# Message passing on a graph: gathering one tile's source rows by columns in every other pair of groups

### What is the reference?

```python
msg_in = jnp.concatenate([nodes[row], nodes[col], edge_features], axis=-1)
messages = relu(msg_in @ mW1 + mb1) @ mW2 + mb2
aggregated = jax.ops.segment_sum(messages, col, num_segments=12500)
upd_in = jnp.concatenate([nodes, aggregated], axis=-1)
y = relu(upd_in @ uW1 + ub1) @ uW2 + ub2
out = layernorm(nodes + y)
```

### What was edited?

Only every other pair from 11 on (11, 13, ..., 207) builds its eighth tile without GpSimd; in the other pairs GpSimd gathers all eight. The second tiles are gone. In a pair with columns SyncE copies 28 rows (their addresses set up six at a time before the DMAs), ScalarE copies 52 columns, 28 of them a step earlier than the other 24, and VectorE copies 48 in two halves.

```diff
+COL_STEP = 2
-COL_ROWS = 12
-COL_ACT = 60
-COL_LOAD = 20
-COL_DVE = 28
+COL_ROWS = 28
+COL_ACT = 52
+COL_LOAD = 28
+COL_DVE = 24
+ROW_GROUP = 6
...
         def has_cols(p):
-            return COL_FROM <= p < PAIRS
+            return COL_FROM <= p < PAIRS and (p - COL_FROM) % COL_STEP == 0
...
         def gathers_of(p):
-            return rows_of(p) if is_last(p) else PT - has_cols(p) - is_two(p)
+            return rows_of(p) if is_last(p) else PT - has_cols(p)
...
         def has_rows(p):
-            return COL_FROM <= p < LAST_PAIR
+            return has_cols(p) and p < LAST_PAIR
...
-                for n, reg in enumerate(load_regs(sp, p, 0, COL_ROWS)):
-                    src = sp.snap(reg, donate=True, min_val=0, max_val=N - 1)
-                    sp.dma_start(gath[n:n + 1, k, COL_TILE * H:PW], table_src[bass.ds(src, 1), :]).then_inc(rows_in[k], 16)
+                regs = load_regs(sp, p, 0, COL_ROWS)
+                for first in range(0, COL_ROWS, ROW_GROUP):
+                    of = [table_src[bass.ds(sp.snap(reg, donate=True, min_val=0, max_val=N - 1), 1), :] for reg in regs[first:first + ROW_GROUP]]
+                    for row in of:
+                        sp.lower_ap_dma(row)
+                    for n, row in enumerate(of):
+                        sp.dma_start(gath[first + n:first + n + 1, k, COL_TILE * H:PW], row).then_inc(rows_in[k], 16)
...
                 if has_cols(p + 2):
-                    if p + 2 == COL_FROM:
-                        first_regs(p + 2)
-                    held = act_regs.pop() + load_regs(act, p + 2, COL_ROWS + COL_LOAD, COL_LOAD)
-                    copy_batch(act, nc.scalar.copy, to, COL_ROWS, held)
-                    for start in range(COL_ROWS + 2 * COL_LOAD, DVE_FROM, COL_LOAD):
-                        done = copy_batch(act, nc.scalar.copy, to, start, load_regs(act, p + 2, start, COL_LOAD))
-                    done.then_inc(cols_act, 1)
-                if p >= TWO_FIRST - TWO_EVERY - 1 and p % 2 == 0 and two_for(p):
-                    copy_two(act, nc.scalar.copy, p, 0, two_act)
-                if p + 2 >= COL_FROM and has_cols(p + 3):
+                    start = COL_ROWS + COL_LOAD
+                    copy_batch(act, nc.scalar.copy, to, start, load_regs(act, p + 2, start, DVE_FROM - start)).then_inc(cols_act, 1)
+                if has_cols(p + 3):
                     first_regs(p + 3)
+                    copy_batch(act, nc.scalar.copy, (k + 3) % SLOTS, COL_ROWS, act_regs.pop()).then_inc(cols_act, 1)
```

More of the change, by code:

```diff
@@ L96 @@
 COL_MADE = 6
[L97 to L103, removed]
+TAB = (PAIRS + 2) // 2
 LAST_ROWS = TILES - 1
@@ L108 @@
 SUM_ROWS = -(-(N + P) // P) * P
-assert TWO_FIRST - TWO_EVERY - 1 >= COL_FROM - 2 and TWO_FIRST % TWO_EVERY == TWO_AT and TWO_AT % 2 == 0 and TWO_EVERY * TWO_PART == P
-assert RAW + SLOTS < COL_FROM <= EARLY and COL_MADE + 4 < COL_FROM < SLOTS * LAG
+assert RAW + SLOTS < COL_FROM <= EARLY and (LAST_PAIR - COL_FROM) % COL_STEP == 0 and COL_MADE + 4 < COL_FROM < SLOTS * LAG
 assert SLOTS < RAW < 2 * SLOTS and sorted(ZEROS_ACT + ZEROS_DVE) == list(range(-(-(XN + 1) // XL)))
@@ L154, in gnn_kernel @@
         col_x = sb("col_x", [D, SLOTS, P])
-        two_x = sb("two_x", [D, 2, P])
         root = sb("root", [P, 1])
@@ L260, in gnn_kernel @@
         cols_listed = sem("cols_listed")
-        two_act = sem("two_act")
-        two_dve = sem("two_dve")
         cols_turned = sem("cols_turned")
@@ L479, in has_rows, with first_rows @@
         def has_rows(p):
-            return COL_FROM <= p < LAST_PAIR
+            return has_cols(p) and p < LAST_PAIR
+        def first_rows(p):
+            return has_rows(p) and not has_rows(p - SLOTS)
         def rows_got(p):
@@ L656, in load_rows @@
                 sp.wait_ge(hsum_made, p - SLOTS + 1)
-                if not has_rows(p - SLOTS):
-                    sp.wait_ge(gath_zero, p - COL_FROM + 1)
+                if first_rows(p):
+                    sp.wait_ge(gath_zero, sum(first_rows(q) for q in range(COL_FROM, p + 1)))
                 let(sp)
-                for n, reg in enumerate(load_regs(sp, p, 0, COL_ROWS)):
-                    src = sp.snap(reg, donate=True, min_val=0, max_val=N - 1)
-                    sp.dma_start(gath[n:n + 1, k, COL_TILE * H:PW], table_src[bass.ds(src, 1), :]).then_inc(rows_in[k], 16)
+                regs = load_regs(sp, p, 0, COL_ROWS)
[5 more added lines that the diff above has]
+                        sp.dma_start(gath[first + n:first + n + 1, k, COL_TILE * H:PW], row).then_inc(rows_in[k], 16)
             sp.wait_ge(consts, 1)
@@ L869, in pre @@
                     by_cols = has_cols(p) and (j == col_tile(p) or j == TILES and is_last(p))
-                    two = is_two(p) and j == TWO_TILE
                     mm = nc.tensor.matmul(to[0:m, j * H:(j + 1) * H], lhs[:, k, j * P:j * P + m], rhs[:, k, :], start=True,
[L872 to L876, removed]
+                                          stop=not by_cols)
                     if by_cols:
@@ L880, in pre @@
                         if j == col_tile(p):
-                            pe.wait_ge(cols_act, col_batches(p) + is_last(p))
+                            pe.wait_ge(cols_act, 2 * col_batches(p) + is_last(p))
                             pe.wait_ge(cols_dve, 2 * col_batches(p))
@@ L906, in step @@
                 if it * SLOTS + k == COL_MADE + 1:
-                    pe.wait_ge(cols_listed, 4)
+                    pe.wait_ge(cols_listed, 2)
                     for half in range(2):
@@ L1247, in add_gathered @@
                     dve.wait_ge(last_made, len(LAST_TILES))
[L1248 to L1253, removed]
+                at = slice(0, rows_of(p) * H)
                 nc.vector.tensor_tensor(hid[:, k, at], ps_pre[k % 2][:, at], gath[:, k, at], ALU.add).then_inc(hsum_made, 1)
-                if COL_FROM <= p + SLOTS < COL_FROM + SLOTS:
+                if first_rows(p + SLOTS):
                     dve.wait_ge(hsum_made, p + 1)
@@ L1296, in step @@
                     dve.wait_ge(idx_last_in, 16)
[L1297 to L1301, removed]
+                    for at_f, at_i in ((slice(0, LAST_PAIR), slice(COL_TILE, LAST_PAIR * PT, PT)),
+                                       (slice(LAST_PAIR, 2 * TAB), slice(LAST_PAIR * PT + LAST_ROWS, LAST_PAIR * PT + LAST_ROWS + 2 * TAB - LAST_PAIR))):
                         nc.vector.tensor_copy(col_f[:, at_f], idx_all[:, at_i]).then_inc(cols_listed, 1)
@@ L1325, in step @@
                     copy_batch(dve, nc.vector.tensor_copy, to, DVE_FROM, held).then_inc(cols_dve, 1)
-                if p >= TWO_FIRST - TWO_EVERY - 1 and p % 2 == 1 and two_for(p):
-                    copy_two(dve, nc.vector.tensor_copy, p, P // 2, two_dve)
             def tail(i):
```

### Where does the old version spend its time?

How to read it: one execution, slowest core, us unless ns; L and a number is a source line. 1 busy time by engine, 2 the same in 40 slices (tenths; PEclk the granted TensorE clock), 3 DMA queues, 4 the chain that set the end, 5 groups by cost and what they waited for, 6 DMA issues and landing times.

```text
span 1902.4 us, 63311 instructions
## 1 busy us (share of the span) xinstructions
PE 1437.5 (76%) x8842; PEld 1337.4 (70%) x8842; DVE 1581.8 (83%) x13232; ACT 1543.3 (81%) x13345; POOL 1372.0 (72%) x1465
## 2 busy tenths in 40 slices
PE   6787776877777777877777787777777777777888
PEld 6676766766766776766776676676676766777777
DVE  5568888888888888888888888888888888888884
ACT  3258888888888888888888888888888888888884
POOL 7767777777777777777777777767777777777760
PEclk8897788778778778778877877878877878877775
DMA  9744444444444444444444444443444444444430
GB/s 225 197 120 122 124 117 123 115 125 118 115 114 125 116 118 122 116 122 116 124 117 118 121 113 120 119 112 112 126 114 113 119 119 113 126 116 116 125 107 7
DMA packets 123451, 228.54 MB, mean 120 GB/s; under 512 B 50894, under 2 KB 72425, under 8 KB 122575
## 3 DMA queue, kind: packets, MB, share of 16 engines
q1 hardware_dynamic: 68342, 125.25, 22.6%
q0 software_dynamic: 46432, 93.61, 19.7%
q10 hardware_dynamic: 8254, 5.59, 1.2%
HBM read 214.65 MB, written 9.60 MB: 118 GB/s over the span
## 4 chain that ended last, share of the span: by engine, by line
ACT 52%; DVE 12%; issue 11%; PE 9%; ACTq 9%; DVEq 4%; DMA 2%; SPq 1%
ACT col_x L512 42%; ACTq L494 7%; DVE col_x L512 7%; PE ps_sum L897 4%; ACT hid L1061 4%; DVEq L494 3%; ACT two_x L449 3%; PE ps_pre L871 3%; DVE lhs L1228 2%; ACT rhs L1023 1%; DVE hid L1254 1%; DMA table_src<-gath 1%; ACTq L510 1%; ACT sq L1115 1%; DVE xdeg L1280 1%
## 5 line engine op out<-in xcount | busy, mean ns | idle before, releaser
L756 POOL DMA_INDIRECT gath<-table_src,idx_all x1403 | 1324.3, 944 | 464.0 <-issue 418.5
L512 ACT COPY col_x<-xdeg 64x1 f32 x11840 | 1136.9, 187 | 116.9 <-issue 116.2
L897 PE MATMUL ps_sum<-onehot,hid 128*128 128x96 f32 x3322 | 584.3, 349 | 419.9 <-ACT rhs L1023 414.1
L897 PEld LDWEIGHTS ps_sum<-onehot,hid 128*128 128x128 f32 x3322 | 549.2, 258 | 459.6 <-issue 456.9
L512 DVE COPY col_x<-xdeg 64x1 f32 x11044 | 711.6, 135 | 142.3 <-issue 132.4
L871 PE MATMUL ps_pre<-rhs,lhs 128*128 128x128 f32 x3226 | 508.5, 323 | 10.9 <-DVE lhs L1228 8.3
L871 PEld LDWEIGHTS ps_pre<-rhs,lhs 128*128 128x128 f32 x3226 | 488.1, 239 | 14.6 <-DVE lhs L1228 10.0
L1228 DVE TENSOR_SCALAR_CACHE_REDUCE lhs<-lhs,place 96x1024 f32<-96x1024 int32 x208 | 262.8, 1263 | 56.8 <-PE ps_sum L804 35.9
L1254 DVE TENSOR_TENSOR hid<-ps_pre,gath 128x1024 f32<-128x1024 f32 x202 | 243.0, 1203 | 11.3 <-ACTq L1056 5.8
L1061 ACT ACTIVATE hid<-hid 128x1024 f32<-128x1024 f32 x202 | 211.8, 1048 | 11.8 <-DVE hid L1254 4.7
L1220 DVE TENSOR_TENSOR onehot<-ps_iota,dst_rel 128x768 f32<-128x768 f32 (+1 forms) x209 | 196.7, 942 | 0.1
(11 more groups left out here) (120 smaller groups left out, 630.9 us busy)
## 6 DMA issues: line engine op xcount, KB each, us to landing
lhs<-in_dst_dram SPq DMA_DIRECT2D x207, 384.0 KB
gath<-table_src SPq DMA_DIRECT2D x2352, 0.5 KB
lhs<-in_edgeT_dram SPq DMA_DIRECT2D x207, 128.0 KB
gath<-table_src,idx_all POOLq DMA_INDIRECT x1403
table_src<-gath SPq DMA_DIRECT2D x12, 512.0 KB, 8.4
xwin<-in_xT_dram SPq DMA_DIRECT2D x208, 24.0 KB
out_dram<-yout ACTq DMA_DIRECT2D x48, 64.0 KB, 2.3
xdeg<-in_xT_dram ACTq DMA_DIRECT2D x4, 512.0 KB, 11.7
```

The costliest lines, as they stand in the source:

```text
L512: ins = copy(col_x[:, k, start + n + j:start + n + j + 1], col)
L756: pool.indirect_dma_start(gath[0:m, k, j * H:(j + 1) * H], None, table_src, src_by_tile(p, j, m)).then_inc(gathered[k], 16)
L897: nc.tensor.matmul(bank[:, 0:WIN], hid[0:m, k, j * H:(j + 1) * H], hot(k, j, m), start=(j == 0), stop=(m == TAIL or j == PT - 1))
```

### What were the times without the change?

| what | value |
| --- | --- |
| median of 3 runs | 1892.63 us (1892.47 to 1901.72) |
| profiled execution's own time | 1904.17 us |
| its span | 1902.4 us |
| TensorE busy | 1437.5 us (76%) |
| VectorE busy | 1581.8 us (83%) |
| ScalarE busy | 1543.3 us (81%) |
| GpSimd busy | 1372.0 us (72%) |
| chain that ended last, largest shares | ScalarE 52%, VectorE 12%, issue 11%, TensorE 9% |

### Faster or slower?

The edit cost 4.8% of the run time.

The kernel after took 1987.54 us (median of 10 runs, 1985.5 to 1989.15) against 1892.89 us before (10 runs, 1891.36 to 1904.56): 1.0485 times as long, 95% interval 1.0465 to 1.0505. The profiled execution after had a span of 1985.7 us and took 1987.47 us, at its median; that of before had taken 1904.17 us, 11 us above its own. So the two traces differ by 83.3 us, the medians by 94.7 us. The kernel before mostly takes either about 1892 us or about 1903 us from one execution to the next, so against its seven runs beside the experiments (median 1902.51 us) the loss is 85 us.

What follows compares the result with a forecast made beforehand. GpSimd's gathers were taken to bound the kernel: 1513 x 1.25 us from 65 us end about 1956 us; with 32 us and few us of start-up waits, span 1990 us, less the profiled excess about 1982 us, range 1965 to 2010.

Steps and rivals of the forecast that it cites:

- GpSimd is full: GpSimd's gathers: 1403 at 1.25 us each need 1754 of 1787 us, leaving only some 35 us of real waits.
- 110 gathers more end no earlier than about 1956 us: GpSimd: 1513 gathers x 1.25 us = 1891 us from 65 us on, so the last cannot end before about 1956 us.
- Part of it comes back at the end: After the last gather: the last full add, 18 us behind it before, would follow within a few us.
- The 32 us: End of the kernel: from the start of the last full add to the end of the span, 32 us.
- 28 rows in every other pair fit on SyncE: SyncE: 28 rows take about 11 us, at 4.81 us for 12, within two pairs of some 18.8 us.
- The step from the profiled span to the median: Whole kernel: profiled execution before lay 11 us above its median, so the 1990 us span leaves about 1982 us.
- The way to the other side: GpSimd's gaps are contention; pitch falls towards 0.94 us, ScalarE and VectorE set the pace, near 1840 us; faster 0.03.

### Why was the prediction right?

The main cause of the slowdown is the number of gathers that GpSimd has to start, 1513 instead of 1403, at 1.248 us each: 137 us, of which 29 us went into waits that GpSimd had before and 25 us came back at the end. Two runs show it. The kernel after with 98 of the gathers left out took 1865.2 us instead of 1987.5 us, 122.3 us or 1.248 us a gather, with all the new column work in place. The kernel before with 98 useless gathers added took 1968.3 us, 65.8 us more than the 1902.5 us measured for it alongside, with all the old column work in place; there the same two savings, 29 and 27 us, make the difference from 122 us.

- **GpSimd is full although its busy share is only 72% and the chain of waits names ScalarE.** Held, with about 35 us of waits left, as predicted. The step was to count the 0.30 us between gathers as part of each, since the pitch (from one start to the next) was 1.25 us already at 65 us, ahead of any column copy. Across the kernels before and after and the three variants VectorE was busy between 57% and 83% of the span, ScalarE between 42% and 81%, and a gather took 944 ns in each; from 600 to 1600 us, four of the five started 801 or 802, and only the kernel before, which at times waited for a free buffer, fewer (782). The Trainium skill, "Perfetto Trace Analysis", section 'What "DMA-bound" means', says that a DMA-bound kernel can be bound by the engine that issues, whose track is then solid DMA slices while descriptors are made. The trace agrees in the main, with one difference: here the slices stand 0.30 us apart, so the track looks 76% full. The 16 DMA engines, which the section names as the other candidate, were busy 44% of that stretch. What the chain said of ScalarE was not wrong either: the kernel after with 98 gathers left out, so with half the column copies and only 12 gathers more than the kernel before, took 37 us less than that kernel beside it.
- **110 gathers more end no earlier than about 1956 us.** Held: 1960.6 us. Of the added 137 us, 29 were paid out of waits that GpSimd had before (about 35 us, now 6); the prediction had put those at 35 us and expected a few to stay.
- **Part of it comes back at the end, since the consumers no longer trail.** Held: 50.1 us after the last gather became 25.1. The 32 us that were taken from the last full add to the end turned out as 27.2 (1958.55 to 1985.7). With the old column copies and 98 gathers more it came back as well (23.4 us after the last gather), so it hangs on GpSimd setting the pace and not on lighter consumers.
- **28 rows in every other pair fit on SyncE.** Held at this pace: 28 DMAs took 10.0 us (about 11 were expected) of the 18.7 us that 15 gathers need for two pairs. They are not far from counting: with 196 gathers fewer than the kernel after, SyncE's queue had 65% of the chain.
- **The step from the profiled span to the median was mis-sized.** The prediction took 11 us off its 1990 us because the profiled execution before lay that far above its median, and said 1982; written out, the sum gives 1979, and no term stands for the other 3 us. The span was 1985.7 us, 4 us below 1990, but the kernel after showed no such distance (1987.47 us profiled, 1987.54 us median), and its ten runs spread over 3.7 us where those of before spread over 13.2. So the errors partly cancelled, and that the number came within 6 us is in part luck.
- **The way to the other side, a pitch that falls when VectorE and ScalarE are relieved, did not come.** The pitch stayed at 1.248 us. The Trainium skill, "SBUF — State Buffer", section "SBUF: two separate sides", says that VectorE's fp32 copies from SBUF to SBUF can lock GpSimd out of the port through which it writes descriptors. No run here shows that for these copies of one element a partition: with 11,044 of them or with 4,780, a gather took 944 ns, and in the kernel before with 98 gathers more, which has the 11,044, no gap called issue was longer than 0.3 us (the kernel before has some of up to 1.4 us; they went with the copies still there).

### What carries over to other kernels?

Judge how full an issuing engine is by its pitch times its count against the stretch in which it works, not by its busy share: 1403 x 1.25 us filled 98% of the 1787 us between first and last gather, while the page said 72%. The chain of waits names one of several engines that are nearly level; before work is moved off the named one, ask which engine takes it and how much slack that one has, which was about 35 us here for 137 us of new work. Where an engine is suspected, leave some of its instructions out of the new kernel and add useless copies of them to the old one. The price of one shows where the engine already sets the pace (1.248 us a gather); where it still has waits, a part of the price disappears in them (0.67 us a gather), and the trace must say how much.

### What did the runs show of the hardware?

- The pitch of the 128-row gathers was the same, 801 or 802 in 1000 us or 1.248 us each, in four kernels whose other engines differed by up to nearly a factor of two in load, and a gather itself took 944 ns at the mean in all five. The gathers of node rows that precede them, 64 floats a row instead of 128, stand in the kernel after at the same pitch, so half the bytes did not make it shorter:

```profile
61.93 0.94 POOL L710 DMA_INDIRECT raw_x<-in_x_dram,idx_all  x1 [0.30 <-issue]
63.18 0.94 POOL L710 DMA_INDIRECT raw_x<-in_x_dram,idx_all  x1 [0.30 <-issue]
```

- TensorE ran slower in the kernel after, and the chain that ended last has only 4% of TensorE: the mean granted clock was 0.74 of full speed against 0.80 between 600 and 1600 us, a matmul of edge features 361 ns against 323. It stood idle before those matmuls for 547 us in all, waiting for VectorE's `lhs`, where before that wait was 8.3 us; before, it had waited 414 us for ScalarE's `rhs` ahead of its sums instead. That the lower clock cost nothing is argued from these waits; no run changed the clock alone.
- SyncE's row DMAs took 0.36 us each with the addresses set up six at a time (28 in 10.01 us) against 0.40 us one by one (12 in 4.81 us); the mean over all whole bursts between 150 us and the last gathers is 0.36 against 0.41 us.
